# A fused transformer block on one core: half of the transfers of four combining stages, and of two first weight loads, issued by ScalarE instead of SyncE

## The chip, the cores and the metric

The kernel runs on one core of a Trainium2 chip. The metric is the device time of one execution, in microseconds (us). A core has TensorE (PE in the profile, its weight loads PEld), VectorE (DVE), ScalarE (ACT), GpSimd (POOL) and SyncE (SP), and 16 DMA engines that carry the transfers which those five engines issue. A transfer is issued into a queue of the engine that issues it; the profile numbers the queues (q1 is the one that SP feeds here, q0 the one that GpSimd feeds).

## The reference, cut to what matters

The input is one sequence of T = 4096 tokens with D = 256 features. Six blocks follow one another, each on a layer norm of the running sum x:

```
x = x + 0.5 * switch_moe(norm(x))     # 8 experts, 1 expert per token, 256 slots per expert
x = x + favor_attention(norm(x))
x = x + 0.5 * switch_moe(norm(x))
x = x + 0.5 * top2_moe(norm(x))       # 8 experts, 2 experts per token, 640 slots per expert
x = x + causal_attention(norm(x))
x = x + 0.5 * top2_moe(norm(x))

switch expert:  y = relu(a @ w1[e] + b1[e]) @ w2[e] + b2[e]
top2 expert:    y = (silu(a @ wg[e]) * (a @ wu[e])) @ wd[e]
```

Tokens that found no slot pass through unchanged in the switch block, and add nothing in the top-2 block. The change concerns only the four mixture-of-experts blocks. In the profile they are called switch_a, switch_b, top_a and top_b.

## The kernel before

Each block is cut into stages. A stage gives every engine its own instruction list and ends with a barrier of all engines, so a stage's time runs from one barrier to the next, and no transfer of the next stage is issued ahead of it. A mixture-of-experts block has three stages.

The routing stage norms x into `m.xn` (x_normed in the profile), writes the normed tokens to DRAM (`m.tokens`), and works out which token goes to which slot.

The experts stage goes over 8 experts. GpSimd gathers the tokens of an expert from DRAM, one indirect transfer for each 128 slots (line 927: five for a top-2 expert, two for a switch expert). SP loads the weights into the space of `m.xn`, which holds no tokens by then. In a top-2 block these are three transfers of 1 MB for an expert: wg and wu (line 665, both counted by the semaphore `w1_in`) and wd (line 668, `w2_in`). There is one buffer for each, so after the first expert SP waits until the piece before has been split. TensorE waits for all gathers of the expert (line 694), transposes the tokens, and ScalarE and VectorE split tokens and weights into a high and a low part. ScalarE's own list in this stage begins with `turned`, the high part of the transposed tokens (line 762), and goes on with `split_up`, which first waits for wg and wu (line 769). The results are written to `m.outs` in DRAM (expert_outs) by indirect transfers of GpSimd. The end of the stage waits until they have landed.

The combining stage adds the experts' results to x. It goes in 4 groups of `FETCH` = 8 tiles (8 x 128 tokens, 1 MB). In a switch block (K = 1) there is one piece of 1 MB for each group, in a top-2 block (K = 2) there are two, for a token's first and second expert; the first goes to `got[0]`, which is `m.xn`, the second to `got[1]`. SP issues all pieces at once, in the order in which VectorE wants them (line 967), each with a semaphore of its own. VectorE waits for a piece (line 981) and adds its 8 tiles to x, one instruction a tile (line 985). No other engine has anything to do in this stage. In the last block, top_b, the sum goes out as well: SP waits until a group is complete and issues a store of 1 MB (line 973), and it waits for the four stores at the end.

What sets the order around the change is thus nothing but the order of each engine's own list, the semaphores, and what the 16 DMA engines make of what lies in the queues.

Of the kernel before, what the change touches and what calls it, by code (L numbers as in the profile page):

```python
# [23 lines left out]
P = 128  # L24
T = 4096
# [6 lines left out]
FETCH = 8  # L32
# [70 lines left out]
def token_tiles(dram, n):  # L103

    return dram.rearrange("b (t p) d -> (b p) t d", p=P)[:, n * FETCH:(n + 1) * FETCH, :]
# [476 lines left out]
def experts_stage(nc, m, w, top2):  # L582
# [19 lines left out]
    with ExitStack() as ctx:  # L602
# [9 lines left out]
        w1 = [free[:, r * first:(r + 1) * first].rearrange("p (u k f) -> p u k f", u=UP, k=KC) for r in range(RAW)]  # L612
        free = free[:, RAW * first:]
        w2 = [free[:, r * second:(r + 1) * second].rearrange("p (c d) -> p c d", c=FC) for r in range(RAW)]
# [15 lines left out]
        w1_dram = [v.rearrange("e (k p) f -> e p k f", p=P) for v in w.up]  # L630
        w2_dram = w.down.rearrange("e (c p) d -> e p c d", p=P)
# [18 lines left out]
        with stage(nc, name, "w1_in0 w1_in1 w2_in0 w2_in1 bias_in b1_turned b1_ready turned turned_high turned_out "  # L650
# [10 lines left out]
            @block.sync  # L661
            def _(sp):
                def load(e, r):
                    for u in range(UP):
                        sp.dma_start(w1[r][:, u], w1_dram[u][e]).then_inc(w1_in[r], 16)

                def load_down(e, r):
                    sp.dma_start(w2[r], w2_dram[e]).then_inc(w2_in[r], 16)

                load(0, 0)  # L670
                load_down(0, 0)
                if not top2:
                    sp.dma_start(b1r[:], w.up_b.rearrange("e (c p) -> (e c) p", p=P)).then_inc(s.bias_in, 16)
                    sp.dma_start(b2[:], w.down_b.partition_broadcast(P)).then_inc(s.bias_in, 16)
                if RAW == 2:
                    load(1, 1)
                    load_down(1, 1)
                with sp.Fori(RAW, E) if RAW == 1 else sp.Fori(1, E // 2) as turn:
                    for r in range(RAW):
                        e = turn * RAW + r  # L680

                        sp.wait_ge(s.w1_low, (e - RAW + 1) * PIECES)
                        load(e, r)
                        sp.wait_ge(s.w2_low, (e - RAW + 1) * 2)
                        load_down(e, r)
# [72 lines left out]
            def _(act):  # L758
                def turned(e, h, tiles):
                    for i in tiles:  # L760
                        act.wait_ge(s.turned, e * S + i + 1)
                        nc.scalar.copy(aTp[:, HIGH, :, i * P:(i + 1) * P],
                                       psT[:, (h * S + i) % 2, 0:D].rearrange("p (k n) -> p k n", k=KC))\
                            .then_inc(s.turned_high, 1)
# [17 lines left out]
                def high(e, j):  # L782
# [2 lines left out]
                    act.wait_ge(s.done if top2 else s.gated, e * U + (j + 3))  # L785
                    nc.scalar.copy(hidp[:, HIGH, c, q * W:(q + 1) * W], prod[:, j % PR, :]).then_inc(s.hid_high, 1)

                turned(0, 0, range(S))
                for q in range(PIECES):
                    split_up(0, 0, 0, q)  # L790
# [162 lines left out]
def combine_stage(nc, m, name, top2, out):  # L953

    K = 2 if top2 else 1
    groups = NT // FETCH
    with ExitStack() as ctx:
        got = [m.xn, ctx.enter_context(nc.sbuf_tensor(name + "_got1", [P, NT, D], F32)) if top2 else None]
        with stage(nc, name, "added stored " + " ".join(f"in{n}" for n in range(K * groups))) as (block, s):
            fetched = s[2:]  # L960

            @block.sync
            def _(sp):
                for g in range(groups):
                    for k in range(K):
                        rows = slice(k * T + g * FETCH * P, k * T + (g + 1) * FETCH * P)
                        sp.dma_start(got[k][:, g * FETCH:(g + 1) * FETCH, :],
                                     m.outs[rows, :].rearrange("(t p) d -> p t d", p=P))\
                            .then_inc(fetched[g * K + k], 16)
                if out is not None:  # L970
                    for g in range(groups):
                        sp.wait_ge(s.added, (g + 1) * K * FETCH)
                        sp.dma_start(token_tiles(out, g), m.x[:, g * FETCH:(g + 1) * FETCH, :])\
                            .then_inc(s.stored, 16)
                    sp.wait_ge(s.stored, 16 * groups)

            @block.vector
            def _(dve):
                for g in range(NT // FETCH):
                    for k in range(K):  # L980
                        dve.wait_ge(fetched[g * K + k], 16)
                        if k:
                            dve.wait_ge(s.added, (g * K + k) * FETCH)  # L983
                        for t in range(g * FETCH, g * FETCH + FETCH):
                            nc.vector.scalar_tensor_tensor(  # L985
                                out=m.x[:, t, :], in0=got[k][:, t, :], scalar=m.gate[k][:, t:t + 1],
                                in1=m.x[:, t, :], op0=ALU.mult, op1=ALU.add).then_inc(s.added, 1)
# [1094 lines left out]
```

## Time and profile before

| | us |
|---|---|
| median of three runs | 4357.22 |
| lowest and highest of the three | 4350.66, 4357.98 |
| span of the profiled execution, first to last instruction | 4335.5 |
| median less span | 21.7 |
| combining stages, first issue of SP to the last of VectorE's additions | 18.3, 18.4, 31.7, 31.9 |

The four combining stages come together to 100 us of the span. They lie in the order switch_a (from 208.26 us), switch_b (1062.29), top_a (1615.79) and top_b (4297.87). The profile gives the span of the profiled execution alone; its time with what lies around the span isn't shown, so a sum made on the span is carried over to the median as a difference.

To read the rows below: a timeline row has its start, its length, the engine, the line, the operation, what it writes and reads, and how many instructions it merges; in square brackets stands how long the engine sat idle before it and what ended that. SPq is SP's sequencer; the length of a DMA_DIRECT2D there is the time that issuing took, not that of the transfer. A DMA share is the time that the packets took, over the time of 16 engines; since packets overlap a little, it goes over 1.

### The profile page before, as it was taken

The numbers are of one execution on the slowest core, as the hardware profiler recorded it, in microseconds if no ns is written. First come the engines' busy times: TensorE is split into PE (matmuls) and PEld (weight loads), VectorE is DVE, ScalarE is ACT, GpSimd is POOL, SyncE is SP. The second block draws the span as 40 slices with busy tenths as digits, with TensorE's granted clock in tenths as the row PEclk, the third lists the DMA queues.
The fourth block names the chain that finished last, engine by engine and source line by source line (L and its number), as shares of the span: only waits on it lengthen the run. The fifth ranks groups of instructions, "written<-read, shape, count | busy, mean of one in ns | idle before, by whom it ended". The sixth has DMA issues, their size and how long they took to land. (4 is left out here: it accounts for less than half of the span.)

```text
span 4335.5 us, 72124 instructions
## 1 busy us (share of the span) xinstructions
PE 3506.3 (81%) x25066; PEld 2060.6 (48%) x25066; DVE 2925.4 (67%) x5502; ACT 2070.6 (48%) x4273; POOL 451.7 (10%) x635
## 2 busy tenths in 40 slices
PE   4865999457459975799998999799997999727995
PEld 2831777346259974333323333233323333217995
DVE  5664566766765546789928997389937998375555
ACT  2634333135124432456674667556683667603441
POOL 0310112312012201100000000000000000002210
PEclk7987899778669997799998999899997999858997
DMA  6415667054122212300001000100001000003323
GB/s 231 151 60 119 71 69 75 3 178 143 39 90 103 98 69 96 112 16 12 1 1 41 15 5 1 27 23 12 1 1 41 15 5 1 20 20 118 110 90 129
DMA packets 236376, 261.37 MB, mean 60 GB/s; under 512 B 18912, under 2 KB 216416, under 8 KB 235872
## 3 DMA queue, kind: packets, MB, share of 16 engines
q1 hardware_dynamic: 225376, 228.77, 20.1%
q0 software_dynamic: 10752, 29.37, 1.9%
q8 instruction: 146, 2.39, 0.2%
q14 instruction: 102, 0.84, 0.1%
HBM read 183.88 MB, written 74.19 MB: 60 GB/s over the span
## 5 line engine op out<-in xcount | busy, mean ns | idle before, releaser
L1604 DVE TENSOR_REDUCE attn_pmax<-attn_psS 128x1 f32<-128x512 f32 (+3 forms) x2304 | 1318.7, 636 | 148.0 <-PE attn_psS L1511 84.2
L1582 ACT ACTIVATE attn_prob<-attn_psS 128x512 f32<-128x512 f32 (+3 forms) x2304 | 1141.9, 567 | 557.1 <-PE attn_psS L1532 421.9
L1511 PE MATMUL attn_psS<-attn_K,attn_Q 96*128 96x512 bf16 (+3 forms) x2304 | 795.1, 378 | 88.9 <-DMA attn_Q<-qk_parts 67.0
L1532 PE MATMUL attn_psS<-attn_Q,attn_K 98*128 98x512 bf16 (+3 forms) x2304 | 790.4, 369 | 31.7 <-DVE attn_pmax L1604 31.1
L1549 PE MATMUL attn_psO<-attn_prob,attn_V 128*32 128x512 f32 (+3 forms) x4608 | 584.6, 576 | 4.6 <-ACT attn_oT L1593 4.6
L1532 PEld LDWEIGHTS attn_psS<-attn_Q,attn_K 98*128 98x128 bf16 x2304 | 216.3, 98 | 666.8 <-DVE attn_pmax L1604 284.1
L1511 PEld LDWEIGHTS attn_psS<-attn_K,attn_Q 96*128 96x128 bf16 x2304 | 225.0, 100 | 323.6 <-DVE attn_pmax L1604 120.6
L1623 DVE RECIPROCAL attn_rden<-attn_psM 128x512 f32<-128x512 f32 x32 | 107.1, 3348 | 271.5 <-PE attn_psM L1557 271.5
L1491 POOL TENSOR_TENSOR attn_aT<-attn_oT,attn_rden 128x512 f32<-128x512 f32 x32 | 40.4, 1262 | 1884.2 <-DVE attn_rden L1623 1884.2
L1549 PEld LDWEIGHTS attn_psO<-attn_prob,attn_V 128*32 128x32 f32 x4608 | 95.5, 108 | 177.1 <-ACT attn_prob L1582 119.6
L1941 DVE TENSOR_TENSOR favor_a<-favor_psA,favor_mask 128x512 f32<-128x512 f32 x128 | 82.2, 683 | 125.7 <-PE favor_psA L1783 125.7
L638 PE MATMUL top_b_x_psG<-top_b_x_aTp,top_b_x_w1p 128*128 128x320 f32 x768 | 135.1, 312 | 3.0 <-DVE top_b_x_w1p L841 3.0
L638 PE MATMUL top_a_x_psG<-top_a_x_aTp,top_a_x_w1p 128*128 128x320 f32 x768 | 134.9, 311 | 3.0 <-DVE top_a_x_w1p L841 3.0
L638 PE MATMUL top_b_x_psU<-top_b_x_aTp,top_b_x_w1p 128*128 128x320 f32 x768 | 134.7, 311 | 0.0
L638 PE MATMUL top_a_x_psU<-top_a_x_aTp,top_a_x_w1p 128*128 128x320 f32 x768 | 134.2, 310 | 0.0
L875 DVE TENSOR_TENSOR x_normed<-top_b_x_sg,top_b_x_psU 128x320 f32<-128x320 f32 x128 | 62.2, 486 | 105.6 <-ACT top_b_x_sg L803 105.6
L875 DVE TENSOR_TENSOR x_normed<-top_a_x_sg,top_a_x_psU 128x320 f32<-128x320 f32 x128 | 62.2, 486 | 104.9 <-ACT top_a_x_sg L803 104.9
L1587 ACT CAST attn_Q<-attn_psS 2x512 bf16<-2x512 f32 x128 | 73.8, 577 | 121.9 <-PE attn_psS L1522 116.5
L803 ACT ACTIVATE top_b_x_sg<-top_b_x_psG 128x320 f32<-128x320 f32 x128 | 55.9, 437 | 146.8 <-PE top_b_x_psU L638 146.4
L803 ACT ACTIVATE top_a_x_sg<-top_a_x_psG 128x320 f32<-128x320 f32 x128 | 55.9, 437 | 146.2 <-PE top_a_x_psU L638 145.8
L638 PE MATMUL top_a_x_psY<-top_a_x_w2p,top_a_x_hidp 128*128 128x256 f32 x960 | 121.5, 285 | 0.0
L638 PE MATMUL top_b_x_psY<-top_b_x_w2p,top_b_x_hidp 128*128 128x256 f32 x960 | 121.5, 285 | 0.0
(626 smaller groups left out, 5757.7 us busy)
## 6 DMA issues: line engine op xcount, KB each, us to landing
x_normed<-in_L_ffn_w SPq DMA_DIRECT2D x32, 1024.0 KB, 6.3
tokens<-x_normed SPq DMA_DIRECT2D x16, 1024.0 KB, 4.5
x_normed<-expert_outs SPq DMA_DIRECT2D x16, 1024.0 KB, 10.4
x_normed<-in_L_ffn_wg SPq DMA_DIRECT2D x16, 1024.0 KB, 5.0
x_normed<-in_L_ffn_wu SPq DMA_DIRECT2D x16, 1024.0 KB, 7.4
x_normed<-in_L_ffn_wd SPq DMA_DIRECT2D x16, 1024.0 KB, 5.5
qk_parts<-favor_split_parts SPq DMA_DIRECT2D x32, 384.0 KB, 2.7
favor_qs<-qk_parts SPq DMA_DIRECT2D x96, 128.0 KB
```

Of the source, the lines that this page charges most:

```text
L638: last = nc.tensor.matmul(out, parts_l[k][sl], parts_r[k][sr], start=(first and k == 0 and i == 0), stop=(final and k == n - 1 and i == 2))
L803: nc.scalar.activation(sg[:, j % 2, :], psG[:, j % 2, 0:W], ACT.Silu).then_inc(s.gated, 1)
L875: nc.vector.tensor_tensor(prod[:, j % PR, :], sg[:, j % 2, :], psU[:, j % 2, 0:W], ALU.mult).then_inc(s.done, 1)
L1491: nc.gpsimd.tensor_tensor(aT[:], oT[:, i % 2, :], rden[:], ALU.mult).then_inc(s.mul_done, 1)
L1511: mm = nc.tensor.matmul(psS[:, u % SR, 0:n], Q[i % QR][0:STACK, h, qt * P:(qt + 1) * P], K[0:STACK, h, c * QB:c * QB + n], start=True, sto ...
L1532: mm = nc.tensor.matmul(psS[:, u % SR, q0:QB], K[:, h, kt * P:(kt + 1) * P], Q[i % QR][:, h, q0:QB], start=True, stop=not diagonal, skip_g ...
L1549: mm = nc.tensor.matmul(psO[32 * h:32 * h + 32, q0:QB], V[:, kt, h, :], prob[:, n % PR, h, q0:QB], start=(kt == 0), stop=(kt == TB * (i + ...
L1582: nc.scalar.activation(prob[:, k % PR, h, q0:QB], psS[:, ps_unit[ev] % SR, q0:QB], ACT.Exp, scale=DH ** -0.5).then_inc(s.st_done, 1)
L1587: nc.scalar.copy(Q[i % QR][STACK:STACK + 2, ev[2], :], psS[STACK:STACK + 2, ps_unit[ev] % SR, :])\
L1604: nc.vector.tensor_reduce(pmax[:, i % 2, qt * G + h, c:c + 1], psS[:, u % SR, 0:n], AX.X, ALU.max).then_inc(s.s_used, 1)
L1623: nc.vector.reciprocal(rden[:], psM[:]).then_inc(s.recip_done, 1)
L1941: nc.vector.tensor_tensor(a[:, 8 * half + b:8 * half + 8:2, :], psA[:, b], bc(mask[:].unsqueeze(1), [P, 4, P]), ALU.mult)\
```

## The change

In the combining stage ScalarE gets a list of its own. With K = 2, SP issues the four pieces of the first experts and ScalarE the four of the second. With K = 1, SP issues groups 0 and 2 and ScalarE groups 1 and 3. The stores of the last block are split in the same way: 0 and 2 by SP, 1 and 3 by ScalarE, each with its own wait for VectorE. VectorE's list is the same as before. In the experts stage of a top-2 block SP issues wg of expert 0, and ScalarE issues wu and wd of expert 0 before anything else. In a switch block, and from expert 1 on, the weights are issued as before.

```diff
-                load(0, 0)
-                load_down(0, 0)
+                sp.dma_start(w1[0][:, 0], w1_dram[0][0]).then_inc(w1_in[0], 16)
+                if not top2:
+                    load_down(0, 0)
...
+                if top2:
+                    act.dma_start(w1[0][:, 1], w1_dram[1][0]).then_inc(w1_in[0], 16)
+                    act.dma_start(w2[0], w2_dram[0]).then_inc(w2_in[0], 16)
                 turned(0, 0, range(S))
...
                 for g in range(groups):
-                    for k in range(K):
-                        rows = slice(k * T + g * FETCH * P, k * T + (g + 1) * FETCH * P)
-                        sp.dma_start(got[k][:, g * FETCH:(g + 1) * FETCH, :],
+                    if K == 2 or g % 2 == 0:
+                        rows = slice(g * FETCH * P, (g + 1) * FETCH * P)
+                        sp.dma_start(got[0][:, g * FETCH:(g + 1) * FETCH, :],
                                      m.outs[rows, :].rearrange("(t p) d -> p t d", p=P))\
-                            .then_inc(fetched[g * K + k], 16)
+                            .then_inc(fetched[g * K], 16)
                 if out is not None:
-                    for g in range(groups):
+                    for g in range(0, groups, 2):
                         sp.wait_ge(s.added, (g + 1) * K * FETCH)
                         sp.dma_start(token_tiles(out, g), m.x[:, g * FETCH:(g + 1) * FETCH, :])\
                             .then_inc(s.stored, 16)
                     sp.wait_ge(s.stored, 16 * groups)
+
+            @block.scalar
+            def _(act):
+                for g in range(groups):
+                    if K == 2 or g % 2 == 1:
+                        k = K - 1
+                        rows = slice(k * T + g * FETCH * P, k * T + (g + 1) * FETCH * P)
+                        act.dma_start(got[k][:, g * FETCH:(g + 1) * FETCH, :],
+                                      m.outs[rows, :].rearrange("(t p) d -> p t d", p=P))\
+                            .then_inc(fetched[g * K + k], 16)
+                if out is not None:
+                    for g in range(1, groups, 2):
+                        act.wait_ge(s.added, (g + 1) * K * FETCH)
+                        act.dma_start(token_tiles(out, g), m.x[:, g * FETCH:(g + 1) * FETCH, :])\
+                            .then_inc(s.stored, 16)
```

SP's list in the combining stage of top_b, before: the branch at line 962 opens it; the pieces alternate between x_normed (first experts) and top_b_combine_got (second experts). The first three of the eight are shown.

```order
L43 UNCONDITIONAL_BRANCH
L46 ISA x22
L962 UNCONDITIONAL_BRANCH
L967 DMA x_normed<-expert_outs 128x8x256
L967 DMA top_b_combine_got<-expert_outs 128x8x256
L967 DMA x_normed<-expert_outs 128x8x256
```

SP's list there now:

```order
L43 UNCONDITIONAL_BRANCH
L46 ISA x22
L966 UNCONDITIONAL_BRANCH
L971 DMA x_normed<-expert_outs 128x8x256 x4
L977 DMA out<-x_stream 128x8x256 x2
L43 UNCONDITIONAL_BRANCH
L46 ISA x10
```

And ScalarE's, which had nothing there before; the first two rows are its last work of the experts stage.

```order
L807 ACTIVATE top_b_x_sg<-top_b_x_psG 128x320
L787 CAST top_b_x_hidp<-x_normed 128x320 x2
L43 UNCONDITIONAL_BRANCH
L981 UNCONDITIONAL_BRANCH
L987 DMA top_b_combine_got<-expert_outs 128x8x256 x4
L993 DMA out<-x_stream 128x8x256 x2
L43 UNCONDITIONAL_BRANCH
```

So the first piece that VectorE waits for stands at the head of SP's list as before, and the second, which stood behind it in the same list, now stands at the head of another.

SP's list at the start of the experts stage of top_a, before:

```order
L661 UNCONDITIONAL_BRANCH
L665 DMA x_normed<-in_L_ffn_wg 128x2x1024
L665 DMA x_normed<-in_L_ffn_wu 128x2x1024
L668 DMA x_normed<-in_L_ffn_wd 128x8x256
L678 UNCONDITIONAL_BRANCH
```

ScalarE's list there now; the row of line 395 is its last work of the routing stage, those of lines 763 and 773 are `turned` and `split_up` of expert 0.

```order
L395 ACTIVATE top_a_ex<-top_a_ex 128x256
L43 UNCONDITIONAL_BRANCH
L758 UNCONDITIONAL_BRANCH
L790 DMA x_normed<-in_L_ffn_wu 128x2x1024
L791 DMA x_normed<-in_L_ffn_wd 128x8x256
L763 CAST top_a_x_aTp<-top_a_x_psT 128x2x128 x5
L773 CAST top_a_x_w1p<-x_normed 128x2x256 x8
```

The two issues of wu and wd left SP's list and stand ahead of ScalarE's first instruction of the stage.

## Rows read from the trace of the kernel before

**Rows 1.** The page: span, and the chain that ended last, by line.

```profile
span 4335.5 us, 72124 instructions
...
DVE x_stream L985 1%; DMA x_normed<-expert_outs 0%; DVEq L43 0%; DVEq L983 0%
```

**Rows 2.** That chain in order of time: start us, us, what.

```profile
4297.87 5.72 DMA x_normed<-expert_outs
...
4303.61 3.27 DVE x_stream L985 x8
```

**Rows 3.** Timeline of SP, combining stage of top_b: start us, us, what.

```profile
4297.87 0.37 SPq L967 DMA_DIRECT2D x_normed<-expert_outs  x1
4298.29 0.58 SPq L967 DMA_DIRECT2D top_b_combine_got<-expert_outs  x1
...
4300.33 3.18 SPq L967 DMA_DIRECT2D top_b_combine_got<-expert_outs  x1
...
4314.79 15.43 SPq L973 DMA_DIRECT2D out<-x_stream  x4
```

**Rows 4.** Timeline of VectorE, same stage.

```profile
4303.61 3.25 DVE L985 SCALAR_TENSOR_TENSOR x_stream<-x_normed,top_b_gate,x_stream 128x256 f32<-128x256 f32 x8 [17.41 <-DMA x_normed<-expert_outs]
...
4326.56 3.25 DVE L985 SCALAR_TENSOR_TENSOR x_stream<-top_b_combine_got,top_b_gate,x_stream 128x256 f32<-128x256 f32 x8
```

**Rows 5.** Stretches, same stage: the last three columns: PE clock, DMA share, GB/s.

```profile
4298.00:4300.00 2.00, 0.00 (x0) 0.00 (x0) 0.00 (x0) 0.00 (x0) 0.00 (x0) 0.50 0.46 63
...
4302.00:4304.00 2.00, 0.00 (x0) 0.00 (x0) 0.39 (x1) 0.00 (x0) 0.00 (x0) 0.50 1.09 385
4316.00:4318.00 2.00, 0.00 (x0) 0.00 (x0) 2.00 (x6) 0.00 (x0) 0.00 (x0) 0.50 1.09 386
...
4330.00:4332.00 2.00, 0.00 (x0) 0.00 (x0) 0.00 (x0) 0.00 (x0) 0.00 (x0) 0.50 0.74 250
```

**Rows 6.** Timeline of all engines, combining stage of switch_a.

```profile
208.26 5.52 SPq L967 DMA_DIRECT2D x_normed<-expert_outs  x4
213.73 12.42 DVE L985 SCALAR_TENSOR_TENSOR x_stream<-x_normed,switch_a_gate,x_stream 128x256 f32<-128x256 f32 x31 [13.30 <-DMA x_normed<-expert_outs]
```

**Rows 7.** Timeline of all engines, combining stage of top_a.

```profile
1615.79 0.37 SPq L967 DMA_DIRECT2D x_normed<-expert_outs  x1
...
1621.25 3.25 DVE L985 SCALAR_TENSOR_TENSOR x_stream<-x_normed,top_a_gate,x_stream 128x256 f32<-128x256 f32 x8 [17.12 <-DMA x_normed<-expert_outs]
```

**Rows 8.** A stretch of the combining stage of switch_a, columns as in rows 5.

```profile
216.00:218.00 2.00, 0.00 (x0) 0.00 (x0) 2.00 (x6) 0.00 (x0) 0.00 (x0) 0.50 1.10 352
```

**Rows 9.** Half microseconds at its start, columns as in rows 5.

```profile
209.50:210.00 0.50, 0.00 (x0) 0.00 (x0) 0.00 (x0) 0.00 (x0) 0.00 (x0) 0.50 0.57 156
210.00:210.50 0.50, 0.00 (x0) 0.00 (x0) 0.00 (x0) 0.00 (x0) 0.00 (x0) 0.50 0.73 170
210.50:211.00 0.50, 0.00 (x0) 0.00 (x0) 0.00 (x0) 0.00 (x0) 0.00 (x0) 0.50 0.95 315
```

**Rows 10.** Timeline of all engines, start of the experts stage of top_a.

```profile
1235.45 0.46 SPq L668 DMA_DIRECT2D x_normed<-in_L_ffn_wd  x1
...
1240.63 0.99 POOL L927 DMA_INDIRECT top_a_x_a<-tokens,top_a_fetch  x1 [0.30 <-issue]
...
1246.43 1.11 PE L698 MATMUL top_a_x_psT<-ident,top_a_x_a 128*128 128x128 f32 x4 [15.96 <-DMA top_a_x_a<-tokens,top_a_fetch]
...
1247.16 0.80 ACT L762 CAST top_a_x_aTp<-top_a_x_psT 128x256 fp32r<-128x256 f32 x2 [116.69 <-PE top_a_x_psT L698]
```

**Rows 11.** DMA issues from 1233 to 1251 us: transfer, KB, us to landing.

```profile
x_normed<-in_L_ffn_wd SPq DMA_DIRECT2D x1, 1024.0 KB, 11.2
```

**Rows 12.** DMA queues from 1236 to 1240 us: packets, MB, share of 16 engines.

```profile
q1 hardware_dynamic: 381, 1.50, 94.6%
```

**Rows 13.** DMA queues from 1240.5 to 1242 us.

```profile
q1 hardware_dynamic: 103, 0.35, 57.9%
q0 software_dynamic: 85, 0.26, 43.2%
```

## The prediction

> **What bounds the kernel now.** I read the page first for the span, 4335.5 us, and for the chain of work that ended last [rows 1]: it names a single line of the changed code, VectorE's additions (line 985), with the landing of one piece of the experts' results ahead of it. The chain in order of time then shows how top_b ends: 5.72 us from the issue of the first piece to its landing, and from there on VectorE without a break [rows 2]. The timelines say the same from both sides. SP issues the first piece at 4297.87 and the second at 4298.29 [rows 3]; VectorE begins at 4303.61, after an idle time that the first piece ended, and begins its eighth and last piece at 4326.56 [rows 4]. Seven pieces in 22.95 us are 3.28 us each, and no row between has an idle time. So a combining stage has two parts: a wait for the first piece, and after it VectorE's own work, 8 pieces in a top-2 block and 4 in a switch block. The wait is 5.74 us in top_b, 5.46 us in top_a [rows 7] and 5.47 us in switch_a [rows 6]; switch_b reads like switch_a. In this part alone can transfers cost or give back time.
>
> What bounds the transfers? The stretches of top_b show the 16 DMA engines at a share of 1.09 and 385 GB/s, with SP's queue as the only one that carries data, long after the start and up to the end [rows 5]. A piece of 1 MB (1.049 million bytes) then takes 1.049 / 0.385 = 2.72 us, less than VectorE's 3.28. In switch_a the rate is 352 GB/s at a share of 1.10 [rows 8], or 2.98 us. The issue that takes 3.18 us [rows 3] is SP held up because its queue is full, not a price of issuing: the first took 0.37 us. One queue fills the DMA engines by itself.
>
> **The change part by part.**
>
> *The loads of the combining stages.* Of the 8 switch pieces 4 leave SP's queue, of the 16 top-2 pieces 8. The bytes are the same, and the engines that carry them were full. What changes is the order in which they are carried. Before, the first piece lay in one queue ahead of all others and had the engines to itself. Now the head of ScalarE's queue is a piece that VectorE wants second, and it is issued at the same moment, since both lists open behind the same barrier. If the engines share their time evenly between two queues that both hold work, the first piece is through only when about two are through: later by one piece, 2.72 us in a top-2 block and 2.98 us in a switch block. Over the four stages this is 2 x 2.72 + 2 x 2.98 = 11.4 us.
>
> Do they share evenly? No two hardware queues work beside each other in this trace; the nearest rows are at the start of top_a's experts, where SP's weights and GpSimd's gathers meet. From 1240.5 to 1242 us q1 took 57.9% and q0 43.2% [rows 13]: near to halves. But from 1236 to 1240 us SP's queue had the engines alone [rows 12], though GpSimd had already issued gathers, each about 1.3 us after the one before and the fifth at 1240.63 [rows 10]. So one end is a full piece (11.4 us), the other none. I take the sharing, because in the combining stage both queues are fed at the same moment by the same kind of instruction, while the gathers came after the weights and from another kind of issuer.
>
> The Trainium skill, in the page "DMA: Bandwidth & Descriptors", section "Issuing engines are not separate DMA queues", says that transfers started by different engines run on the same 16 DMA engines and interleave, and that issuing from several saves only the time of issuing. The trace agrees on the first half, with the share of 1.09 from one queue. The same page, section "Queues, rings and completion order", has each DMA engine go round robin between its queues, a packet at a time. By that the sum is the upper end, 11.4 us; by the rows from 1236 to 1240 us it would be 0.
>
> From the 11.4 us comes off what a second queue can fill in at the start, where one queue leaves the engines partly idle. In switch_a the shares of three half microseconds are 0.57, 0.73 and 0.95 [rows 9], so (0.43 + 0.27 + 0.05) x 0.5 = 0.38 us of engine time are open. In top_b the engines show a share of 0.46 over the first two microseconds and move only 63 GB/s [rows 5]: the packets there are slow rather than missing, so less is open. I take 0.35 us a stage, 1.4 us in all, between 0 and 0.7 us a stage. Sum: 11.4 - 1.4 = 10.0 us, from 8.6 to 11.4.
>
> *Whether VectorE then stalls later.* With an even split both pieces of a pair land together. In a top-2 block the second pair lands 2 x 2.72 = 5.44 us after the first, and VectorE needs 2 x 3.28 = 6.56 us for a pair: no stall. In a switch block the pair takes 5.96 us against about 6.5 us (31 additions in 12.42 us [rows 6], so 3.2 us for 8): no stall either, by half a microsecond. I count 0, at most 0.5 us for each switch block.
>
> *The stores of top_b.* SP could issue the first store only after its eight loads, at 4314.79 [rows 3]; the last is issued when VectorE is done, the DMA share falls to 0.74 after 4330 [rows 5], and nothing stands behind it. Of the four, ScalarE now issues two, the last among them. What stands behind ScalarE's wait for group 1 is only its wait for group 3. What hides the first three stores is VectorE's work, as before. The last store has the same length on either queue. So 0; if an issue on ScalarE costs more than on SP, it is a fraction of a microsecond, once.
>
> *The weights of expert 0 in the top-2 blocks.* ScalarE's two issues, 0.46 us each by SP's row [rows 10], stand ahead of its first cast, which waited 116.69 us for TensorE and began at 1247.16. SP issues the last of the weights at 1235.45, so more than 11 us of ScalarE's idle time hide 1 us of issuing; without that cover it would cost 1 us. SP loses two issues and then waits for expert 1's turn as before. What bounds the start is the fifth gather: issued from 1240.63 to 1241.62, and TensorE begins at 1246.43 when it has landed [rows 10]. wd, issued at 1235.45, took 11.2 us [rows 11] and landed at 1246.65: gathers and weights end together, on engines that were full. Splitting the weights over two queues gives the gathers one of three turns instead of one of two while all queues hold work, but the total is the same, so TensorE's start can hardly move back: 0.5 us at the most for each block. Forward, it can't move by more than 1246.43 - 1241.62 = 4.8 us. I take 0, since the bytes ahead are the same and the gathers, issued 1.3 us apart, need less than a third of the rate anyway.
>
> **Sum.** +10.0 us on the span, 4335.5 to 4345.5; carried over to the median, 4357.2 to 4367.2. That the median lies 21.7 us above the profiled span changes nothing in a difference. About 0.2% (8.7 us) is what a measurement of this kernel can tell from no change; the forecast is just past it.
>
> **The rivals.**
>
> *The order of issue holds (not slower).* The DMA engines go on with what came first. The place is the first piece of each combining stage, the price 0 instead of a piece of 2.72 or 2.98 us, and the point from which it decides is whether SP's first 1 MB is taken in before ScalarE's first counts. For it: the four microseconds in which weights kept gathers out [rows 12], and that SP takes in two pieces within 1 us before it is held up [rows 3]. Against it: the two queues that did share from 1240.5 us on [rows 13]. With 0 to 0.5 us a stage it gives 4357 to 4359 us. This is also the case in which the change in effect does nothing.
>
> *The gathers come through earlier.* With the weights in two queues, of which SP's is empty after 1 MB, GpSimd's queue might meet less in its way. The most is 4.8 us for each top-2 block, 9.6 us in all: 4347.6 us if the combining stages also stay as they are, and about 4357 if they lose their 10 us. Against it: the engines are full from 1236 us on, and the weights now all get in at the very start, ahead of the gathers.
>
> *The other queue wins.* If ScalarE's queue is served better than SP's, the first piece waits for two or more of ScalarE's pieces: 5.4 us and more a stage, over 22 us in all, 4379 us or more. Nothing in the trace speaks for it.
>
> **How the numbers follow.** Sharing of the engines: 0.62, from 4362 to 4371 us with the spread of the runs (the three before lie 7 us apart), two thirds of it past 0.2%. The order of issue holds: 0.25, all within 0.2%. Gathers earlier: 0.09, of which 0.07 is faster by over 0.2%. The other queue wins: 0.04. So slower 0.46, within 0.2% 0.47, faster 0.07. The predicted time is that of the likeliest case, 4367 us. The range from 4352 to 4372 us takes in the sharing, the held order and the weaker half of the earlier gathers, and leaves out the rest; for the likeliest case alone it is 4362 to 4371.
>
> **What would show each step.** If I am right, in the profile after VectorE's first addition of a top-2 block starts about 8 us after SP's first issue instead of 5.5 to 5.7, in a switch block about 8.1 instead of 5.5, its additions then run without idle time, the first pieces of the two queues land within half a microsecond of each other, and the DMA share in the middle stays near 1.09. TensorE's first transpose of top_a's experts stays about 11 us behind the issue of wd, or a few tenths more. If the first addition still starts 5.5 us behind the issue, the order held. If the first transpose comes earlier by microseconds, the gathers gained. A DMA rate well over 386 GB/s with two queues would make the whole argument wrong, since the engines would not have been full.

## The result, and the profile after

The changed kernel takes 4363.4 us (median of 9 runs, 4354.45 to 4368.9), the kernel before, on the same chip, 4350.66 us (9 runs, 4347.32 to 4360.86). The ratio is 1.0023 with a 95% interval from 1.0012 to 1.0033: 10.0 us longer, from 5.2 to 14.4, counted on 4350.66. (The two medians lie 12.7 us apart, the means of the nine runs 9.8.) The forecast was 10.0 us longer.

The page after names the same chain as [rows 1], and a second hardware queue, q10, which is ScalarE's. The rows are the span, the two queues (packets, MB, share of 16 engines) and the chain by line.

```profile
span 4356.9 us, 72124 instructions
...
q1 hardware_dynamic: 208192, 209.89, 18.8%
...
q10 hardware_dynamic: 17184, 18.88, 1.2%
...
DVE x_stream L1004 1%; DMA x_normed<-expert_outs 0%; DVEq L43 0%; DVEq L1002 0%
```

The chain in order of time (start us, us, what) has the same two links at the end of top_b as [rows 2], and the first of them has grown from 5.72 to 7.49 us:

```profile
4317.52 7.49 DMA x_normed<-expert_outs
...
4325.03 3.27 DVE x_stream L1004 x8
```

The timeline of the combining stage of switch_a answers to [rows 6]. Both sequencers start at once (SPq is SP's, ACTq ScalarE's), and the first addition comes at 217.97, 8.17 us behind the first issue, where it was 5.47:

```profile
209.80 1.00 SPq L971 DMA_DIRECT2D x_normed<-expert_outs  x2
209.81 1.16 ACTq L987 DMA_DIRECT2D x_normed<-expert_outs  x2
217.97 12.75 DVE L1004 SCALAR_TENSOR_TENSOR x_stream<-x_normed,switch_a_gate,x_stream 128x256 f32<-128x256 f32 x32 [16.00 <-DMA x_normed<-expert_outs]
```

That of top_b answers to [rows 3, 4]. Eight pieces of VectorE's work follow with no idle time between them, as before, and end 33.7 us behind the first issue instead of 31.9:

```profile
4317.52 9.51 SPq L971 DMA_DIRECT2D x_normed<-expert_outs  x4
4317.52 10.87 ACTq L987 DMA_DIRECT2D top_b_combine_got<-expert_outs  x4
4325.03 3.25 DVE L1004 SCALAR_TENSOR_TENSOR x_stream<-x_normed,top_b_gate,x_stream 128x256 f32<-128x256 f32 x8 [19.20 <-DMA x_normed<-expert_outs]
...
4347.98 3.25 DVE L1004 SCALAR_TENSOR_TENSOR x_stream<-top_b_combine_got,top_b_gate,x_stream 128x256 f32<-128x256 f32 x8
```

The start of top_a's experts answers to [rows 10]. TensorE's first transpose comes 11.84 us behind the issue of wg; before it was 11.92 (1234.51 to 1246.43). In top_b it is 12.08 after and 12.12 before. ScalarE's first cast still waits 116.60 us, ahead of which its two issues took 0.48 and 0.49 us.

```profile
1250.04 0.38 SPq L670 DMA_DIRECT2D x_normed<-in_L_ffn_wg  x1
1250.05 0.48 ACTq L790 DMA_DIRECT2D x_normed<-in_L_ffn_wu  x1
1250.56 0.49 ACTq L791 DMA_DIRECT2D x_normed<-in_L_ffn_wd  x1
...
1261.88 1.12 PE L699 MATMUL top_a_x_psT<-ident,top_a_x_a 128*128 128x128 f32 x4 [15.88 <-DMA top_a_x_a<-tokens,top_a_fetch]
1262.61 0.80 ACT L763 CAST top_a_x_aTp<-top_a_x_psT 128x256 fp32r<-128x256 f32 x2 [116.60 <-PE top_a_x_psT L699]
```

Over the four stages, from the starts in the timelines:

| us behind the stage's first issue | switch_a | switch_b | top_a | top_b | sum |
|---|---|---|---|---|---|
| first addition, before | 5.47 | 5.42 | 5.46 | 5.74 | 22.1 |
| first addition, after | 8.17 | 8.03 | 7.41 | 7.51 | 31.1 |
| end of the last addition, before | 18.3 | 18.4 | 31.7 | 31.9 | 100.3 |
| end of the last addition, after | 20.9 | 20.8 | 33.6 | 33.7 | 109.0 |

The first additions come 9.0 us later in all, and the stages are 8.7 us longer. That is the change's own loss as the two traces show it; the timed difference, 5.2 to 14.4 us, contains it.

The span grew by more, 21.4 us, and the rest, 12.7 us, lies outside these stages. 8.4 us of it lie between the combining stages of switch_a and switch_b, where the first attention block runs. VectorE's additions to x_normed there (columns: least, median and greatest ns of one, then first and last start) run over 359.8 us in the profile before, and over 376.6 us after; they also begin earlier, so that only a part of this reaches the span.

```profile
L1931 DVE TENSOR_TENSOR x_normed<-favor_psM,favor_xb x32: 423/425/426, 456.2 to 816.0; 128x256 f32 x28, 128x256 f32<-128x256 f32 x4
```

```profile
L1950 DVE TENSOR_TENSOR x_normed<-favor_psM,favor_xb x32: 424/425/426, 451.8 to 828.4; 128x256 f32 x28, 128x256 f32<-128x256 f32 x4
```

Experiment 4, below, shows a block of that length in the unchanged kernel.

### The profile page after: what moved, and what is told of

It is laid out like the page before. It is cut to its first block and busy times, and to the rows that moved or that the text cites. A ratio compares the mean times of both kernels' runs of the same rounds, so it can differ in the third digit from the quotient of the medians.

```text
span 4356.9 us, 72124 instructions
## 1 busy us (share of the span) xinstructions
PE 3521.9 (81%) x25066; PEld 2067.0 (47%) x25066; DVE 2927.2 (67%) x5502; ACT 2072.1 (48%) x4273; POOL 452.0 (10%) x635
```

## The experiments

Times of a set are compared with the kernel before as it ran beside that set: 4358.27 us for experiments 1 to 4, 4356.74 for 5 to 8, 4358.38 for 9 and 10. The table has the waits as the traces show them, summed over the four stages.

| | ratio to before, 95% interval | first addition, sum | stages to the last addition, sum |
|---|---|---|---|
| before, first profile | | 22.1 | 100.3 |
| the change | 1.0023 (1.0012 to 1.0033) | 31.1 | 109.0 |
| 1 pieces alone | 1.0016 (1.0007 to 1.0025) | 31.0 | 108.9 |
| 2 weights alone | 0.9992 (0.9983 to 1.0001) | 21.9 | 100.1 |
| 3 all pieces by ScalarE | 1.0004 (0.9995 to 1.0013) | 22.0 | 102.3 |
| 4 before, again | 0.9995 (0.9986 to 1.0004) | 22.0 | 100.1 |
| 5 SyncE leads | 1.0011 (1.0002 to 1.0021) | 22.1 | 103.0 |
| 6 half a piece at once | one run, not compared | 28.7 | 108.7 |
| 7 halves on both queues | 0.9993 (0.9984 to 1.0002) | 21.6 | 100.4 |
| 8 first piece in four | 1.0005 (0.9996 to 1.0014) | 11.5 | 103.5 |
| 9 two pieces halved | 0.9997 (0.9986 to 1.0008) | 15.6 | 97.3 |
| 10 small first transfer | 0.9993 (0.9984 to 1.0002) | 11.8 | 97.7 |

**1. The pieces alone.** The combining stage's loads are split as in the change; the four stores and expert 0's weights stay with SP.

```diff
                 for g in range(groups):
-                    for k in range(K):
...
+                    if K == 2 or g % 2 == 0:
...
+            @block.scalar
+            def _(act):
+                for g in range(groups):
+                    if K == 2 or g % 2 == 1:
+                        k = K - 1
...
```

> Only the pieces of the combining stages are split between the two queues; the stores of the last block and the first expert's weights stay with SyncE. Theory A (the head of the second queue shares the DMA engines with the first piece): all of the loss is here, VectorE's first addition 7.4 to 8.2 us behind the first issue as in the changed kernel, 9 us longer than before. Theory B (the loss lies in ScalarE's stores or in the weights on ScalarE's queue): no longer than before.

The ratio is 1.0016 (1.0007 to 1.0025), 7.0 us longer; the 8.7 us of the traces lie within this interval and within that of the change. In top_b (timeline of SP, ScalarE and VectorE) the first addition comes 7.47 us behind the issue:

```profile
4319.16 9.13 SPq L967 DMA_DIRECT2D x_normed<-expert_outs  x4
4319.17 11.24 ACTq L983 DMA_DIRECT2D top_b_combine_got<-expert_outs  x4
4326.63 1.67 DVE L995 SCALAR_TENSOR_TENSOR x_stream<-x_normed,top_b_gate,x_stream 128x256 f32<-128x256 f32 x4 [19.14 <-DMA x_normed<-expert_outs]
```

The sums, 31.0 and 108.9 us, are those of the whole change within 0.2 us. The loss is in these transfers; theory B falls.

**2. The weights alone.** Only wu and wd of expert 0 move.

```diff
-                load(0, 0)
-                load_down(0, 0)
+                sp.dma_start(w1[0][:, 0], w1_dram[0][0]).then_inc(w1_in[0], 16)
+                if not top2:
+                    load_down(0, 0)
...
+                if top2:
+                    act.dma_start(w1[0][:, 1], w1_dram[1][0]).then_inc(w1_in[0], 16)
+                    act.dma_start(w2[0], w2_dram[0]).then_inc(w2_in[0], 16)
```

> Only wu and wd of expert 0 of the two top-2 blocks move to ScalarE's queue. Theory A: 0, TensorE's first transpose 11.9 to 12.1 us behind the stage's first issue, as before. Theory B: the part of the 9 us that isn't in the loads; or a gain of up to 4.8 us a block, if the gathers come through earlier.

The ratio is 0.9992, its interval takes in 1. The timeline of top_a has the first transpose 11.84 us behind the issue of wg, as in the change; in top_b it is 11.95.

```profile
1250.85 0.38 SPq L670 DMA_DIRECT2D x_normed<-in_L_ffn_wg  x1
...
1262.69 1.11 PE L699 MATMUL top_a_x_psT<-ident,top_a_x_a 128*128 128x128 f32 x4 [15.88 <-DMA top_a_x_a<-tokens,top_a_fetch]
```

Neither a gain nor a loss: the rival in which the gathers come through earlier falls too, since at most 0.2 us of its 4.8 showed, and the unchanged kernel of experiment 4 has 11.88 and 11.97 us in the same two places.

**3. All pieces by ScalarE.** One queue again, only another one; SP keeps the stores.

```diff
-                for g in range(groups):
-                    for k in range(K):
-                        ...
-                        sp.dma_start(got[k][:, g * FETCH:(g + 1) * FETCH, :],
...
+            @block.scalar
+            def _(act):
+                for g in range(groups):
+                    for k in range(K):
+                        ...
+                        act.dma_start(got[k][:, g * FETCH:(g + 1) * FETCH, :],
```

> All pieces of the combining stages are issued by ScalarE, in the old order, in one queue; SyncE keeps the stores and the weights. Theory A (two queues that share): the first addition 5.4 to 5.8 us behind the first issue as before, 0 in the time. Theory C (ScalarE's queue is slower by itself, or dearer to issue into): the first addition later than 6 us, and several us longer than before.

The first additions are where they were, 22.0 us in all: ScalarE's queue is no slower for these pieces, and theory C falls. The first three stages have their old length. Only top_b is 2 us longer, which I had not expected. Its timeline of VectorE shows three waits late in the stage, for pieces that before were always there:

```profile
4324.34 3.26 DVE L988 SCALAR_TENSOR_TENSOR x_stream<-x_normed,top_b_gate,x_stream 128x256 f32<-128x256 f32 x8 [17.51 <-DMA x_normed<-expert_outs]
...
4340.86 3.25 DVE L988 SCALAR_TENSOR_TENSOR x_stream<-top_b_combine_got,top_b_gate,x_stream 128x256 f32<-128x256 f32 x8 [0.20 <-DMA top_b_combine_got<-expert_outs]
4345.15 3.26 DVE L988 SCALAR_TENSOR_TENSOR x_stream<-x_normed,top_b_gate,x_stream 128x256 f32<-128x256 f32 x8 [1.03 <-DMA x_normed<-expert_outs]
4349.52 3.26 DVE L988 SCALAR_TENSOR_TENSOR x_stream<-top_b_combine_got,top_b_gate,x_stream 128x256 f32<-128x256 f32 x8 [1.12 <-DMA top_b_combine_got<-expert_outs]
```

SP's first store stood behind eight loads before and went out at 4314.79, 16.9 us behind the first issue [rows 3]. Here SP has no loads, so it goes out 12.0 us behind it, and shares the DMA engines with loads that VectorE still needs. From 4331 to 4345 us SP's stores took 1.75 MB and the loads 3.61 MB of what the engines moved, and the loads landed 4.3 to 5.3 us apart from the sixth on, where they had landed 2.6 to 3.0 us apart. It looks like the same mechanism at another place: what was ordered by one queue is mixed by two. That the early stores are the cause is argued from the timeline; no run took them away alone.

**4. The kernel before, again.**

> The kernel before, unchanged, as a run of its own. All theories: 0. It shows how far two sets of runs of one program lie apart, and whether the first attention block, in which the profile of the changed kernel lost 11 us that no transfer of the change touches, changes its length from run to run by itself.

The ratio is 0.9995 (0.9986 to 1.0004). The row of the first attention block, in the same columns as above, shows 377.5 us where the first profile of this very program had 359.8:

```profile
L1931 DVE TENSOR_TENSOR x_normed<-favor_psM,favor_xb x32: 424/425/425, 454.7 to 832.2; 128x256 f32 x28, 128x256 f32<-128x256 f32 x4
```

So the block varies by itself by more than the change costs. From the first to the last of these additions, TensorE's granted clock, which changes between 1.2 and 2.4 GHz, was on average 0.97 of the higher in the first profile (456.2 to 816.4 us), 0.93 in that of the change (451.8 to 828.8) and 0.92 here (454.7 to 832.6). VectorE was busy for 224.6 us in each, TensorE for 345.3, 361.8 and 363.0 us; times the clock these come to 334 to 336 us. By this estimate TensorE did the same work at a lower clock; what lowered it, no run shows. The profiled execution here took 4361.31 us with a span of 4359.6: only 1.7 us lie around the span.

**5. SyncE leads.** Both queues, but ScalarE waits for the first piece.

```diff
                 for g in range(groups):
                     for k in range(K):
...
+                        if (g * K + k) % 2 == 0 or g * K + k == 1:
...
+            @block.scalar
+            def _(act):
+                act.wait_ge(fetched[0], 16)
+                for g in range(groups):
+                    for k in range(K):
+                        if (g * K + k) % 2 == 1 and g * K + k > 1:
...
```

> Both queues stay in use, but SyncE issues the first two pieces of each combining stage and every second one after, and ScalarE issues its pieces only when the first piece has landed. Theory A (the loss is what the head of the second queue takes from the first piece): the first addition 5.4 to 5.8 us behind the first issue again, 0 in the time, at most 2 us of later stalls. Theory C (a second queue costs by being used): 8 to 9 us longer, as in the changed kernel.

The first addition is back at 5.4 to 5.7 us in all four stages. The timeline of top_b:

```profile
4318.08 0.37 SPq L968 DMA_DIRECT2D x_normed<-expert_outs  x1
...
4323.61 6.56 ACTq L985 DMA_DIRECT2D top_b_combine_got<-expert_outs  x3
4323.62 3.25 DVE L997 SCALAR_TENSOR_TENSOR x_stream<-x_normed,top_b_gate,x_stream 128x256 f32<-128x256 f32 x8 [17.20 <-DMA x_normed<-expert_outs]
```

A second queue costs the first piece nothing as long as it is silent while that piece is on its way. The time is still 1.0011 (1.0002 to 1.0021) of before, 4.8 us: the stages are 2.7 us longer, by waits for later pieces of 0.5 to 0.7 us each. That is a little more than the 2 us that were allowed for.

**6. Half a piece at once.** As 5, but ScalarE issues 512 KB of the last piece ahead of its wait.

```diff
...
+                g, k, few = groups - 1, K - 1, FETCH // 2
+                tiles = slice(g * FETCH, g * FETCH + few)
+                act.dma_start(got[k][:, tiles, :], ...).then_inc(fetched[g * K + k], 16)
                 act.wait_ge(fetched[0], 16)
...
```

> As the kernel in which SyncE leads, but ScalarE issues half a piece (512 KB, of the last piece, which is wanted last) at once, and the rest after the first piece has landed. Theory A with an even split: the first piece is late by those 512 KB, 1.36 us in a top-2 block and 1.49 us in a switch block, so the first addition 6.8 to 7.0 us behind the first issue. Theory D (a fixed price of starting two queues together): late by as much as with a whole piece, 7.4 to 8.2 us.

The first additions come 7.17, 7.72, 6.94 and 6.84 us behind the first issue. The queues up to the moment at which SP's queue had moved the bytes of its first piece (top_b, 4310 to 4317.05 us: packets, MB, share) show that the half piece had gone by then to the last packet:

```profile
q1 hardware_dynamic: 1031, 1.05, 49.4%
q10 hardware_dynamic: 528, 0.52, 21.1%
```

In the top-2 blocks it is the expected 6.8 to 7.0 us. In the switch blocks it is later, by 0.2 us in switch_a and more in switch_b, where SP began 0.3 us behind ScalarE:

```profile
1069.37 0.38 ACTq L982 DMA_DIRECT2D x_normed<-expert_outs  x1
1069.67 4.08 SPq L968 DMA_DIRECT2D x_normed<-expert_outs  x3
```

The delay grows with what the other queue holds, which speaks for sharing and against a fixed price (theory D). It doesn't grow in proportion to the piece: the half costs 6.6 us over the four stages (0.3 of it from SP's later issue in switch_b), the whole piece 9.0. It is nearer to the proportion of what ScalarE's queue had moved by the same moment, 0.52 MB here and 0.72 MB in the changed kernel, as shown below.

**7. Halves on both queues.** Each piece is carried by both, in the order of use, and VectorE waits for both halves.

```diff
...
+                        half = slice(g * FETCH + 0, g * FETCH + FETCH // 2)
+                        rows = slice(k * T + half.start * P, k * T + half.stop * P)
+                        sp.dma_start(got[k][:, half, :],
...
+            @block.scalar
...
+                        half = slice(g * FETCH + FETCH // 2, g * FETCH + FETCH)
...
-                        dve.wait_ge(fetched[g * K + k], 16)
+                        dve.wait_ge(fetched[g * K + k], 32)
```

> Every piece is cut in two halves of 512 KB, one on each queue, in the order in which VectorE wants them. Theory A: both queues carry the first piece first, so the first addition 5.4 us behind the first issue or a little earlier; what two queues fill in at the start shows here alone, 0 to 0.7 us a stage, 0 to 2.8 us in all. Theory C: later than before.

The first addition in top_b comes 5.32 us behind the first issue, 21.6 us over the four stages against 22.0 in experiment 4:

```profile
4319.92 0.37 SPq L968 DMA_DIRECT2D x_normed<-expert_outs  x1
4319.93 0.47 ACTq L984 DMA_DIRECT2D x_normed<-expert_outs  x1
...
4325.24 3.25 DVE L996 SCALAR_TENSOR_TENSOR x_stream<-x_normed,top_b_gate,x_stream 128x256 f32<-128x256 f32 x8 [16.99 <-DMA x_normed<-expert_outs]
```

So two queues that keep the order make no loss, and what they fill in at the start is 0.1 us a stage, hardly more than the sums of one-queue runs differ by (21.9 to 22.1). The time is not to be told from before (0.9993, 0.9984 to 1.0002).

**8. The first piece in four.** A try at a kernel faster than both: SP alone, four transfers of 2 tiles in place of the first.

```diff
+                        if g == 0 and k == 0:
+                            for n in range(CUTS):
+                                tiles = slice(n * STEP, (n + 1) * STEP)
+                                sp.dma_start(got[0][:, tiles, :], ...).then_inc(first[n], 16)
+                            continue
```

> SyncE alone, as before, but the first piece of each combining stage is cut into four transfers of 2 tiles (256 KB), each with a semaphore of its own. If a stage is a wait for the first transfer and then VectorE's work, the first addition comes earlier by the time of 768 KB, 2.0 us in a top-2 block and 2.2 in a switch block: 3.3 to 3.7 us behind the first issue, 8 us shorter in all, less what VectorE waits for the second to fourth transfer (0 to 1 us a stage).

VectorE starts 2.7 to 3.3 us behind the first issue, earlier even than expected, and then waits for more than it gained. The timeline of VectorE in top_b, whose first issue was at 4319.66:

```profile
4322.53 1.67 DVE L998 SCALAR_TENSOR_TENSOR x_stream<-x_normed,top_b_gate,x_stream 128x256 f32<-128x256 f32 x4 [14.54 <-DMA x_normed<-expert_outs]
4324.78 1.67 DVE L998 SCALAR_TENSOR_TENSOR x_stream<-x_normed,top_b_gate,x_stream 128x256 f32<-128x256 f32 x4 [0.57 <-DMA x_normed<-expert_outs]
4329.74 3.25 DVE L998 SCALAR_TENSOR_TENSOR x_stream<-top_b_combine_got,top_b_gate,x_stream 128x256 f32<-128x256 f32 x8 [3.29 <-DMA top_b_combine_got<-expert_outs]
```

The wait of 3.29 us is for the second, uncut piece, which is there only 10.1 us behind the first issue; in the kernel before VectorE took it up without a wait after its first piece [rows 4], about 9 us behind the first issue. Why four small transfers delay the second megabyte, no run shows; with the two transfers of experiment 10 it landed at 8.0 us. The stages became 3.2 us longer.

**9 and 10. Two pieces halved; a small first transfer.** SP alone in both; `parts` holds the tiles of each transfer of the first pieces.

```diff
+    parts = [(4, 4), (4, 4)]          # experiment 9
+    parts = [(2, 6)]                  # experiment 10
+    parts += [(FETCH,)] * (K * groups - len(parts))
...
-                        sp.dma_start(got[k][:, g * FETCH:(g + 1) * FETCH, :],
...
+                        for tiles, landed in zip(parts[g * K + k], fetched[g * K + k]):
+                            rows = slice(k * T + t * P, k * T + (t + tiles) * P)
+                            sp.dma_start(got[k][:, t:t + tiles, :], ...).then_inc(landed, 16)
+                            t += tiles
```

> SyncE alone; the first two pieces of each combining stage are cut into two transfers of 512 KB, each with a semaphore of its own, the others stay whole. Theory A (a stage is the wait for the first transfer and then VectorE's work): the first addition 1.4 us earlier, 4.0 to 4.3 us behind the first issue, and no wait later than 0.3 us, 5 us shorter in all. If cut transfers cost the start of the stage what four of 256 KB cost it (2 MB landed at 10.1 us instead of 8.4), VectorE waits later for what it gained, and nothing is left.

> SyncE alone; the first piece of each combining stage is cut into 256 KB and 768 KB, the others stay whole. The first addition 2.7 to 3.3 us behind the first issue, then VectorE waits for the 768 KB, which land where the whole piece did, 5.5 us. So at the most the work on 2 tiles is gained, 0.8 us a stage, 3.3 us in all; 0 if the second piece lands later than before.

With two pieces halved, the first addition in top_b comes 3.86 us behind the issue and one wait of 0.44 us follows before the third piece (in the switch blocks this wait is 1.1 and 1.3 us, where 0.3 at most had been expected):

```profile
4319.09 3.26 DVE L992 SCALAR_TENSOR_TENSOR x_stream<-x_normed,top_b_gate,x_stream 128x256 f32<-128x256 f32 x8 [15.53 <-DMA x_normed<-expert_outs]
...
4326.08 3.26 DVE L992 SCALAR_TENSOR_TENSOR x_stream<-x_normed,top_b_gate,x_stream 128x256 f32<-128x256 f32 x8 [0.44 <-DMA x_normed<-expert_outs]
```

With the small first transfer VectorE starts at 2.82 us and waits 1.74 us for the 768 KB:

```profile
4323.19 0.88 DVE L992 SCALAR_TENSOR_TENSOR x_stream<-x_normed,top_b_gate,x_stream 128x256 f32<-128x256 f32 x2 [14.48 <-DMA x_normed<-expert_outs]
4325.82 2.46 DVE L992 SCALAR_TENSOR_TENSOR x_stream<-x_normed,top_b_gate,x_stream 128x256 f32<-128x256 f32 x6 [1.74 <-DMA x_normed<-expert_outs]
```

The stages are 2.9 and 2.6 us shorter than before in the traces, where 5 and at most 3.3 had been expected. The times, 0.9997 and 0.9993, can't be told from no change, as a gain of that size couldn't. No version here is shown to beat the kernel before.

## Why the prediction was right, and where it was not

*What bounds a combining stage.* Right. The stage is the wait for the first piece and then VectorE's work without a break; the first part grew and the second did not.

*One queue fills the DMA engines.* Right. At full load the engines moved 387 GB/s with two queues (4326 to 4330 us) and 386 with one [rows 5]. In a stretch of 6 us that begins 0.13 us after the first issue in both, the last column is 262 GB/s with one queue and with two (first the kernel before, then the one after; columns as in rows 5):

```profile
4298.00:4304.00 6.00, 0.00 (x0) 0.00 (x0) 0.39 (x1) 0.00 (x0) 0.00 (x0) 0.50 0.85 262
```

```profile
4317.65:4323.65 6.00, 0.00 (x0) 0.00 (x0) 0.00 (x0) 0.00 (x0) 0.00 (x0) 0.50 0.83 262
```

*The price of the first piece.* The mechanism was right and its terms were mis-sized. The forecast put a whole second piece ahead of the first one's end, 11.4 us in all, and took off 1.4 us for what a second queue fills in at the start. The queues up to the moment at which SP's queue had moved the bytes of its first piece (top_b, 4317 to 4324.16 us) show something else:

```profile
q1 hardware_dynamic: 1033, 1.05, 48.3%
q10 hardware_dynamic: 707, 0.72, 28.7%
```

ScalarE's queue had moved 0.72 MB by then, not 1.05; over the four stages it was about the same, and in switch_a it is 0.72 MB as well. At 385 GB/s these are 1.87 us, and top_a and top_b lost 1.95 and 1.77.

The missing part is a head start. Up to 4320.18 us SP's queue carried packets alone (4317 to 4320.18, then 4320.18 to 4324.16):

```profile
q1 hardware_dynamic: 280, 0.29, 39.3%
```

```profile
q1 hardware_dynamic: 753, 0.76, 55.5%
q10 hardware_dynamic: 707, 0.72, 51.6%
```

Both pieces were issued within 0.01 us of each other, but SP's first packet came 1.06 us behind the first issue and ScalarE's 2.66 us; in the other stages it is 1.05 to 1.06 and 2.67 to 2.75. From then on the queues share nearly evenly, and later (4326 to 4332 us) to within a few packets:

```profile
q1 hardware_dynamic: 1152, 1.16, 54.6%
q10 hardware_dynamic: 1148, 1.15, 54.2%
```

The head start isn't tied to SP. In switch_b of experiment 6 ScalarE issued 0.3 us ahead of SP, and there ScalarE's first packet came at 1.06 us and SP's at 2.72. Why the second queue begins so late, no run shows.

In the switch blocks 0.72 MB at 352 GB/s are 2.05 us, but the loss was 2.70 and 2.61 us. The other 0.6 us a stage lie in the end of the piece. Its semaphore counts to 16, and in switch_a the trace has the 16 counts from 4.99 to 5.45 us behind the issue before the change, and from 7.04 to 8.15 us after it: the first came 2.05 us later, the last, for which VectorE waits, 2.70 us. Why they come further apart there, no run settles.

The filling-in, taken as 0.35 us a stage, measured 0.1 in experiment 7. So the sharing cost 7.8 us instead of 11.4, next to nothing came off it instead of 1.4, and the switch blocks lost 1.2 us that the forecast didn't have: 9.0 us of lost waiting against a forecast of 10.0, and within its 8.6 to 11.4. That the sum came out so close, with three terms off, is partly luck; that the timed difference is 10.0 to the tenth is luck too, with an interval from 5.2 to 14.4.

The even split was the rule of the Trainium skill, "DMA: Bandwidth & Descriptors", section "Queues, rings and completion order". The trace agrees once both queues carry packets, with 753 to 707 and then 1152 to 1148; what it doesn't bear out is the forecast's step from there to a whole piece, for which both queues would have had to start together. The Trainium skill's section "Issuing engines are not separate DMA queues" on the same page says that transfers of several issuing engines run on the same DMA engines and interleave. The trace after agrees, with the near-even packets of q1 and q10 and the unchanged rate of 387 GB/s; the share of 1.09 from one queue, which the prediction named for it, could not show the interleaving.

*What was to be seen.* The first addition at about 8 us came true for the switch blocks (8.17 and 8.03) and was half a microsecond too late for the top-2 blocks (7.41 and 7.51). That the first pieces of the two queues would land within half a microsecond of each other was wrong: in each stage ScalarE's first piece landed 1.7 to 2.0 us after SP's (9.16 and 7.49 us behind the first issue in top_b), because SP's queue had its head start.

*No later stall, the stores, the weights.* Counted at 0, and 0 they were: VectorE's additions run without idle time in every stage, the last addition of top_b ends 5.6 us before the end of the span in the profile before and 5.7 in the one after, and experiments 1 and 2 put the whole loss in the pieces and none in the weights.

*The time around the span.* Here a reading was wrong, without harm to the difference. The 21.7 us between the median and the span before were taken for time that lies around the span. Every later profile has about 1.7 us there (4358.66 less 4356.9 in that of the change). The first profile was simply of a shorter execution: its span is 24.1 us below that of experiment 4, the same program, and 16.7 us of this lie between the combining stages of switch_a and switch_b, around the first attention block.

*The rivals.* The order of issue does not hold: if it had, the first addition would have stayed at 5.5 us, and q10 would have moved next to nothing beside q1's first 1024 packets. The gathers did not come earlier (experiment 2). The other queue did not win either; SP's was ahead by its head start.

## What to carry to other kernels

Where one queue fills the DMA engines, as it did here, a second one adds no rate and takes away the order in which the transfers were issued. So before transfers are split over queues, ask which of them is waited for first, and what the heads of the other queues would carry beside it. If two queues are used, let both carry parts of the same transfer, or let the second wait until the first awaited piece has landed; both brought the first wait back here, though neither made the kernel faster, and with the second the kernel still took 0.11% longer (0.02 to 0.21).

## What the runs showed that was not expected

A queue of stores of its own seems to do harm as well (argued, not shown by a run of its own). With SP free of loads, the first store of top_b went out 12.0 us behind the first issue instead of 16.9, and VectorE waited 2.35 us (0.20, 1.03 and 1.12) for loads behind which it had stood before.

Two queues that were first fed within 0.01 us of each other did not start together: the first packet of the second came 1.6 us after that of the first, in all four stages, and only from there on did they share, 753 packets to 707 and later 1152 to 1148.

Cutting the first 1 MB into four transfers brought the first addition 2.9 us earlier (2.87 instead of 5.74 us in top_b) and the landing of the second piece later, so that the stages lost 3.2 us.

And the first attention block, which no transfer of the change touches, was 359.8 us long in one profile of the kernel before and 377.5 in another, more than the whole effect that was to be measured; TensorE's mean granted clock over it was 0.97 and 0.92.
